# Row maxima moved into the score product as two more rows, through DRAM, in a fused vision kernel

**Profile.** The page is one execution under the profiler, slowest core; times in us unless marked ns, Lnnn a source line. Parts: engine busy times, 40 slices in busy tenths (PEclk is TensorE's granted clock), DMA queues, the critical chain, the costliest instruction groups (busy, mean ns, idle before and its releaser), DMA issues.

```text
span 295.7 us, 6337 instructions
## 1 busy us (share of the span) xinstructions
PE 280.9 (95%) x2336; PEld 217.6 (74%) x2336; DVE 205.6 (70%) x394; ACT 173.1 (59%) x330; POOL 146.2 (49%) x286
## 2 busy tenths in 40 slices
PE   5999797999998999999999999999999999999996
PEld 5776666686876666666666665667988898989985
DVE  7759888458989788888898887626936724632323
ACT  2456977665432787767777686866434353435450
POOL 7894489111100127684658675086679389400000
PEclk9999799799999999999999999999999999999999
DMA  6967758996989705657670000000001100200202
GB/s 201 307 198 245 160 189 254 186 278 209 284 261 337 288 3 154 182 185 249 173 202 4 2 2 1 2 3 0 2 0 39 36 0 0 74 0 0 73 0 71
DMA packets 27310, 35.90 MB, mean 121 GB/s; under 512 B 5184, under 2 KB 16272, under 8 KB 27280
## 3 DMA queue, kind: packets, MB, share of 16 engines
q1 hardware_dynamic: 27184, 35.43, 40.2%
q10 hardware_dynamic: 96, 0.07, 0.1%
HBM read 24.42 MB, written 10.49 MB: 118 GB/s over the span
## 4 chain that ended last, share of the span: by engine, by line
PE 69%; DVE 10%; ACT 6%; issue 5%; POOL 4%; DMA 3%; ACTq 1%; SPq 1%; DVEq 0%; POOLq 0%
PE bank L1227 35%; PE bank L1355 9%; PE bank L1307 8%; PE bank L1330 4%; DVE negmax L925 4%; PE bank L1335 4%; PE bank L1373 3%; DMA halo_x<-in_x 2%; PE bank L1244 2%; PE bank L1365 2%; PE bank L1381 1%; ACTq L401 1%; POOL rstd L639 1%; ACT hid L1101 1%; ACT absd L1104 1%
## 5 line engine op out<-in xcount | busy, mean ns | idle before, releaser
L925 DVE TENSOR_REDUCE negmax<-bank 128x2 f32<-128x512 f32 x128 | 82.0, 683 | 6.9 <-PE bank L1307 6.5
L1137 ACT ACTIVATE probs<-bank 128x512 f32<-128x512 f32 x128 | 66.3, 602 | 30.6 <-PE bank L1335 30.6
L979 DVE TENSOR_TENSOR y_l<-yf,y_h 128x512 fp32r<-128x512 f32 x32 | 24.2, 755 | 38.6 <-ACT yf L1163 38.4
L1160 ACT ACTIVATE y_h<-bank,b1col 128x512 fp32r<-128x512 f32 x32 | 22.0, 689 | 47.7 <-PE bank L1227 47.6
L1227 PE MATMUL bank<-w_h,y_h 128*128 128x256 f32 x128 | 36.8, 288 | 0.4 <-DVE osb L987 0.4
L1227 PE MATMUL bank<-w_l,y_h 128*128 128x256 f32 x128 | 36.2, 282 | 0.0
L1227 PE MATMUL bank<-w_h,y_l 128*128 128x256 f32 x128 | 36.1, 282 | 0.0
L1355 PE MATMUL bank<-probs,vals 128*32 128x256 f32 x512 | 34.3, 385 | 0.0
L1307 PE MATMUL bank<-ks,qs 48*128 48x256 f32 x256 | 32.1, 328 | 1.8 <-DVE negmax L925 0.9
L1307 PEld LDWEIGHTS bank<-ks,qs 48*128 48x128 f32 x256 | 19.3, 184 | 15.9 <-DVE negmax L925 7.6
L1330 PE MATMUL bank<-negrow,pick 48*128 48x512 f32 x128 | 26.1, 403 | 0.6 <-DVE pick L1026 0.6
(11 more groups left out here) (164 smaller groups left out, 602.7 us busy)
## 6 DMA issues: line engine op xcount, KB each, us to landing
xr<-in_x SPq DMA_DIRECT2D x8, 768.0 KB, 7.4
qs<-qk_parts SPq DMA_DIRECT2D x48, 128.0 KB, 3.1
ks<-qk_parts SPq DMA_DIRECT2D x48, 128.0 KB, 3.3
qk_parts<-qk_h SPq DMA_DIRECT2D x16, 256.0 KB, 3.2
qk_parts<-qk_l SPq DMA_DIRECT2D x16, 256.0 KB, 3.5
wraw<-in_L_ffn_fc_q SPq DMA_DIRECT2D x4, 512.0 KB, 4.6
wscale<-in_L_ffn_fc_scales SPq DMA_DIRECT2D x4, 512.0 KB, 7.2
out<-osb SPq DMA_DIRECT2D x16, 128.0 KB, 1.8
```

The costliest lines, as they stand in the source:

```text
L925: eng.tensor_reduce(negmax[:, b % 2, u, v], entry_bank(key)[:, :].rearrange("p (t k) -> p t k", t=NT), AX.X, ALU.max, negate=True).then_in ...
L979: eng.tensor_tensor(y_l[:, p % 2, f], yf[:, n % 2], y_h[:, p % 2, f].bitcast(fp32), ALU.subtract).then_inc(s_y, 1)
L1137: eng.activation(probs[:, n % PBUF], p2[n % 4][:, :], ACT.Exp).then_inc(s_exp, 1)
L1160: eng.activation(y_h[:, p % 2, f], src, ACT.Silu, bias=b1col[:, f:f + 1])
```

**Starting point.**

| | before |
|---|---|
| median of 2 runs | 295.6 us (295.22 to 295.98) |
| profiled execution: its time, its span | 297.5 us, 295.7 us |
| PE busy | 280.9 us (95%) |
| DVE busy | 205.6 us (70%) |
| ACT busy | 173.1 us (59%) |
| POOL busy | 146.2 us (49%) |
| first exponential of the slots begins | 94.29 us |
| last exponential of the slots ends | about 198.9 us |

**Computes.**

```python
gray  = einsum('bchw,c->bhw', x, (0.2989, 0.587, 0.114))        # x: 8 x 3 x 256 x 256
h     = abs(conv(gray, scharr)).sum(axis=1) / 2                 # 8 x 256 tokens x 256
z     = layernorm(h)
q, k, v = z@Wq + bq, z@Wk + bk, z@Wv + bv                       # 16 heads of 16
q, k  = einsum('bnhe,ei->bnhi', q, Wp), einsum('bnhe,ei->bnhi', k, Wp)
h     = h + softmax(q k^T / sqrt(16)) v                         # 8 images x 16 heads, 256 x 256 scores
f     = layernorm(h)                                            # then, inside the block, again with gamma, beta
h     = h + (f + 0.5 * (silu(layernorm2(f) @ w1 + b1) @ w2 + b2))  # w1, w2 from integers and scales
return h
```

**Patch.** Maxima as two rows of the stacks.

The stacks grow from 48 to 50 partitions: on the side of the keys two rows of ones, loaded once for each buffer; on the side of the queries the high and low part of the negated maxima, stored to DRAM and loaded into the two rows for each image and half of its heads. The product with `pick` and its preparation on DVE go. The two heads of a slot lie in one tile of two banks, and one exponential reads both. The lead of the scores by query grows from 10 to 12 slots, with the two more heads' work behind the projections of the last pair. The loads of q and k use 8 transfers instead of 12 for the same bytes. POOL splits the maxima one slot sooner, takes attention sums one slot later, and makes its weights on even slots alone.

```diff
-    AHEAD = 10
+    AHEAD = 12
-    PBUF = 11
-    OBUF = 6
+    PBUF = 12
+    PARTS = 2
+    STACK = SPLIT + PARTS
+    OBUF = 7
+    LOADS = 8
...
-                   ("qkv", 3, 0): 6, ("qkv", 3, 1): 7, ("qkv", 3, 3): 8, ("qkv", 3, 4): 9}
-        NEG_AT = {("qkv", 2, 5): 0}
+                   ("qkv", 3, 0): 6, ("qkv", 3, 1): 7, ("qkv", 3, 2): 8, ("qkv", 3, 3): 9, ("qkv", 3, 4): 10, ("qkv", 3, 5): 11}
+        NEG_AT = {("qkv", 2, 5): 0, ("qkv", 3, 3): 1}
...
-            if s == 1:
-                return (0, 1)
-            if i in (3, 7) and b + 1 < B:
+            if s >= 0 and i in (1, 5) and b + 1 < B:
                 return (b + 1, i // 4)
...
+            def stack_ones(r):
+                eng.wait_ge(s_ones[0], 1)
+                for v in range(2):
+                    first = HALF * v + SPLIT
+                    eng.dma_start(ks[first:first + PARTS, r].rearrange("p u (b n) -> p (u b) n", n=N).bitcast(fp32),
+                                  ones[:].unsqueeze(1).broadcast_to([PARTS, 2 * UNITS, N])).then_inc(s_ones[1 + r], 16)
+
+            def store_max(b, half):
+                eng.wait_ge(s_neg, 2 * b + half + 1)
+                eng.dma_start(neg_dram[b, half], negrow[0:MROWS, half].bitcast(fp32)).then_inc(s_negst[half], 16)
+
+            def load_max(b, half):
+                r, c = (b // 2) % 2, (b % 2) * N
+                eng.wait_ge(s_negst[half], 16 * (b + 1))
+                for v in range(2):
+                    first = HALF * v + SPLIT
+                    src = neg_dram[b, half, HALF * v:HALF * v + 4 * PARTS].rearrange("(a u) n -> a u n", a=PARTS)
+                    eng.dma_start(qs[first:first + PARTS, r, 4 * half:4 * half + 4, c:c + N].bitcast(fp32), src).then_inc(s_maxrow[half], 16)
...
             stored(1, 1)
-            for k in range(12):
+            for k in range(LOADS):
+                if k == 2:
+                    store_max(0, 0)
+                if k == 5:
+                    load_max(0, 0)
                 load_qk(1, 1, k)
             for i in range(4):
                 store_qk(3, i)
+            store_max(0, 1)
...
-            for part in range(4):
+            for part in range(2):
                 load_ffn(0, part)
+            load_max(0, 1)
+            for part in range(2, 4):
+                load_ffn(0, part)
 
             for s in range(SLOTS):
+                if neg_after(s - 1):
+                    store_max(*neg_after(s - 1))
+                if neg_after(s - 3):
+                    load_max(*neg_after(s - 3))
...
-            def exp_head(n):
-                eng.wait_ge(s_p2, n // 2 + 1)
+            def exp_slot(s):
+                n = 2 * s
+                eng.wait_ge(s_p2, s + 1)
...
-                eng.activation(probs[:, n % PBUF], p2[n % 4][:, :], ACT.Exp).then_inc(s_exp, 1)
+                eng.activation(probs[:, n % PBUF:n % PBUF + 2].rearrange("p v n -> p (v n)"), p2[s % 2][:].rearrange("p v n -> p (v n)"),
+                               ACT.Exp).then_inc(s_exp, 1)
...
-            eng.wait_ge(s_ident, 1)
-            link(eng.tensor_reduce(picked[:], ident[:].rearrange("p (v c r u) -> p u v c r", v=2, c=8, r=2)[:, :, :, 0], AX.XY, ALU.add))
-            eng.tensor_copy(pick[:], picked[:]).then_inc(s_pick, 1)
...
                 if u % 4 == 0:
-                    wait_drained(eng, ("neg", b, u // 4))
+                    eng.wait_ge(s_maxrow[u // 4], 32 * (b + 1))
...
-                for v in range(2):
-                    rows = slice(HALF * v, HALF * v + SPLIT)
-                    eng.matmul(p2[(n + v) % 4][:, :].rearrange("p (t n) -> p t n", t=NT), pick[rows, u % 4:u % 4 + 1].broadcast_to([SPLIT, P]),
-                               negrow[rows, u // 4].unsqueeze(1).broadcast_to([SPLIT, NT, N]), start=True, stop=False)
                 for t in range(NT):
                     for v in range(2):
-                        rows = slice(HALF * v, HALF * v + SPLIT)
-                        ins = eng.matmul(p2[(n + v) % 4][:, t * N:(t + 1) * N], ks[rows, r, u, c + t * P:c + (t + 1) * P],
-                                         qs[rows, r, u, c:c + N], start=False, stop=t == NT - 1)
+                        rows = slice(HALF * v, HALF * v + STACK)
+                        ins = eng.matmul(p2[s % 2][:, v, t * N:(t + 1) * N], ks[rows, r, u, c + t * P:c + (t + 1) * P],
+                                         qs[rows, r, u, c:c + N], start=True, stop=True)
...
-            spare = [s for s in range(10, SLOTS - 8) if s % 8 in (0, 2, 3, 4, 6, 7)]
+            spare = [s for s in range(8, SLOTS - 8) if s % 2 == 0]
```

More of the change, by code:

```diff
@@ L120, in vit_tower_kernel @@
     masks = at("masks", 141.25, [P, 3, HALF], fp32)
+    ones = at("ones", 142, [PARTS, N], fp32)
     qs = at("qs", 143, [P, 2, UNITS, COLS], fp32r)
@@ L143, in vit_tower_kernel @@
     probs = at("probs", 43, [P, PBUF, NT * N], fp32)
-    otr_b = at("otr_b", 65, [P, 2, N], fp32)
+    otr_b = at("otr_b", 135, [P, 3, N], fp32)
     otr_a = at("otr_a", 139, [P, 4, N], fp32)
@@ L158, in vit_tower_kernel @@
     nt_l = at("nt_l", 107, [P, 2, KE, COLS], fp32r)
-    yf = at("yf", 57, [P, 2, COLS], fp32)
-    osb = at("osb", 61, [P, 2, COLS], fp32)
+    yf = at("yf", 59, [P, 2, COLS], fp32)
+    osb = at("osb", 63, [P, 2, COLS], fp32)
     y_h = at("y_h", 143, [P, 2, FT, COLS], fp32r)
     y_l = at("y_l", 175, [P, 2, FT, COLS], fp32r)
-    qk_dram = nc.dram_tensor("qk_parts", [PAIRS, 2, 2, E, COLS], fp32).ap()
+    MROWS = HALF + 4 * PARTS
+    neg_dram = nc.dram_tensor("max_parts", [B, 2, MROWS, N], fp32).ap()
+    qk_dram = nc.dram_tensor("qk_parts", [PAIRS, 2, E, 2, COLS], fp32).ap()
     def norms_of(p):
@@ L176, in sem @@
             return ctx.enter_context(nc.semaphore(name))
-        bank = [ctx.enter_context(nc.psum_tensor(f"bank{r}", [P, COLS], fp32)) for r in range(8)]
-        p2 = bank[3:7]
-        av = bank[7]
+        bank = [ctx.enter_context(nc.psum_tensor(f"bank{r}", [P, COLS], fp32)) for r in range(3)]
+        p2 = [ctx.enter_context(nc.psum_tensor(f"slot{r}", [P, 2, COLS], fp32)) for r in range(2)]
+        bank += [p2[r][:, v] for r in range(2) for v in range(2)]
+        av = ctx.enter_context(nc.psum_tensor("av", [P, COLS], fp32))
+        bank.append(av)
         s_scharr = sem("scharr_loaded")
@@ L197, in vit_tower_kernel @@
         s_border = sem("gray_borders_zeroed")
-        s_pick = sem("pick_ready")
+        s_ones = [sem("ones_ready"), sem("ones_stacked0"), sem("ones_stacked1")]
+        s_negst = [sem("max_rows_stored0"), sem("max_rows_stored1")]
+        s_maxrow = [sem("max_rows_stacked0"), sem("max_rows_stacked1")]
         s_band = sem("band_ready")
@@ L320, in out_after @@
             b, i = s // UNITS - 1, s % UNITS
-            if b >= 0 and i in ((3, 5) if b < B - 1 else (3, 4)):
-                return (b, i // 4 if b == B - 1 else (i - 3) // 2)
+            if b >= 0 and i in ((3, 7) if b < B - 1 else (3, 4)):
+                return (b, i // 4)
         END = SLOTS + 5
@@ L426, in store_qk @@
                 for part, src in enumerate((qk_h, qk_l)):
-                    eng.dma_start(qk_dram[p, op, part, m * P:(m + 1) * P, :], src[:, i, :].bitcast(fp32)).then_inc(s_store[i], 16)
+                    eng.dma_start(qk_dram[p, op, m * P:(m + 1) * P, (1 - part, part)[op], :], src[:, i, :].bitcast(fp32)).then_inc(s_store[i], 16)
             def load_qk(p, m, k):
                 r = p % 2
-                op, slot, v = k // 6, k // 2 % 3, k % 2
-                part = ((0, 1, 0), (0, 0, 1))[op][slot]
+                op, v = k // 4, k % 2
@@ L434, in load_qk @@
                 dst = (qs, ks)[op]
-                first = HALF * v + slot
-                src = qk_dram[p, op, part, m * P:(m + 1) * P, :].rearrange("(u v d) t -> v d u t", v=2, d=D)[v]
-                eng.dma_start(dst[first:first + SPLIT - 2:3, r, m * 4:(m + 1) * 4, :].bitcast(fp32), src).then_inc(s_load[r][m], 16)
+                rows = qk_dram[p, op, m * P:(m + 1) * P]
+                if k // 2 % 2 == 0:
+                    first, last = HALF * v, HALF * v + 2 * D
+                    src = rows.rearrange("(u v d) a t -> v (d a) u t", v=2, d=D)[v]
+                else:
+                    first, last = HALF * v + 2 * D, HALF * v + 3 * D
+                    src = rows[:, 1 - op].rearrange("(u v d) t -> v d u t", v=2, d=D)[v]
@@ new lines, in load_qk @@
+                eng.dma_start(dst[first:last, r, m * 4:(m + 1) * 4, :].bitcast(fp32), src).then_inc(s_load[r][m], 16)
+            def stack_ones(r):
[4 more added lines that the diff above has]
+                                  ones[:].unsqueeze(1).broadcast_to([PARTS, 2 * UNITS, N])).then_inc(s_ones[1 + r], 16)
@@ L487, in _ @@
                 stored(0, m)
-                for k in range(12):
+                for k in range(LOADS):
                     load_qk(0, m, k)
+            stack_ones(0)
             for i in range(4):
@@ L496, in _ @@
             eng.wait_ge(s_wvready, 1)
+            stack_ones(1)
             stored(1, 0)
```

(79 more changed lines are left out.)

2 lines of the change are left out of this document (removed).

**Forecast.** PE was taken as the bound in the slots, with DVE setting the pace after the change. The terms -6.7 - 3.0 + 2 - 0.5 gave -8.2 us, so 287.4 us, range 281.5 to 292.5.

**After the run.** Run time went up by 1.6%.

The changed kernel takes 302.5 us (median; 298.2 to 307.5) beside 295.9 us before, 2.2% more. The ratio is given as 1.0157 (95% interval 1.0111 to 1.0203) because ratios, here and in the experiments, leave out executions over 1.5% above the fastest of their kernel, which are more than half of those of the changed one. The forecast was 287.4 us.

What follows compares the result with a forecast made beforehand.

Steps and rivals of the forecast that it cites:

- PE is the bound in the slots, so 0.41 us a slot of product is time: In the slots PE, busy 31.7 of 32 us, sets the pace; dropping the product saves 0.41 us a slot, 3.3 in eight.
- Eight slots at 12.2 us: While maxima are reduced, DVE sets the pace and eight slots fall from 13.23 to 12.2 us, saving 6.7 us over 52 slots.
- The maxima's way starts some six slots ahead, which should hide it: In the slots, the maxima's trip through DRAM starts some six slots early, so it should cost no time.
- 3.0 us in the last 12 slots: In the last 12 slots DVE has little to do; ACT limits the saving to about 0.25 us a slot, 3.0 us.
- 2 us lost in the projections, half a microsecond regained: Two more slots of scores in the projections cost 2 us; dropping the selecting column's preparation at the slots' start regains 0.5.
- The way to the other side: Rows of maxima arrive late behind large transfers; PE stands 1 us at each of 16 halves: about 302 us; slower 0.04.
- the lost 6.7 us: The saving forecast for the 52 slots in which maxima are reduced, 6.7 us, taken as lost if rows come late.

**Why the prediction was wrong.**

The kernel got slower by some 2% (302.5 us beside 295.9; 287.4 was forecast, with 281.5 to 292.5 as the range). The main cause has two halves. What the change takes away was not on the path: with the product alone left out, the kernel before took 295.7 us beside 296.7. What the change adds costs time in two places: the first 16 slots take 31.7 us in its profile instead of 25.5, at a granted clock of 0.73 instead of 1.00, and PE waits 6.8 us for keys that come behind a later load of weights. The first half is shown by a run, and so is the load of weights, by 3.6 us in a kernel close to the changed one; why the first slots are slow is in part open. With the load of weights put right and the transfers of ones cut by partition (300.0 us), the first 16 slots still take 6.5 us more than before, while the end of the slots gains 3.4.

- **"PE is the bound in the slots, so 0.41 us a slot of product is time" failed, and it is the step on which the forecast stood.** PE was busy for 31.7 of 32 us and that was read as a limit. With the product alone left out of the kernel before, and nothing else, PE's busy time fell by 3.7 us in 32, eight slots took 13.25 us instead of 13.23, and the whole 295.7 us beside 296.7 (ratio 0.9954, 0.9919 to 0.999). That shows the product off the path. What sets the pace is read from the waits and not shown by a run of its own: a hand-over between two engines. DVE must reduce a bank of scores before PE may refill it, there are three banks, and PE comes back to them only after values and transposes. In the changed kernel between 121 and 148 us PE waited 3.5 us for DVE's reductions and DVE 3.0 us for PE's scores, with neither busy over 87% from 120 to 152 us. By this reading the product filled a gap in PE that the hand-over leaves anyway. The profile of before held the sign: near the "full" PE, DVE idled 12% and PE's weight loads waited for DVE 13 times between 120 and 175 us. The Trainium skill (Perfetto Trace Analysis, Identifying the Most-Contended Engine) says that the busy share of matmuls is no good measure of how close PE is to its peak, and names the share of the peak's arithmetic and the busy share of the weight loads instead. The trace agrees: in those 32 us of the kernel before the weight loads were busy for 20.7 us, 65%.
- **"Eight slots at 12.2 us" failed with it.** They took 13.51 us, 0.28 more than before, because transposes now stand in each pair of slots. With the output's transposes grouped as before, a pair without any took 2.80 us and eight slots 13.24.
- **"The maxima's way starts some six slots ahead, which should hide it" failed in the first slots.** Undisturbed, the store of the rows takes 2.1 us (issued at 134.31, the load at 136.37 in the changed kernel). In the changed kernel with the ones cut by partition and the weights placed as before, the first store took 8.4 us among the loads of q and k and held up all that SP had to issue next; a later one took 5.9 us behind the first layer's weights (99.30 to 105.19), and the whole way 12.4 us from ACT's copy to PE, where six slots are 9.9 us. PE waited 3.6 us for the rows of slots 4 and 8, the clock fell to half around these waits, and slots 0 to 16 took 32.0 us instead of 25.5. But this is not the whole of that loss: in the profile of the changed kernel itself PE waited only 1.1 us for rows, with the ones cut alone 0.3 us, and slots 0 to 16 took 31.7 and 30.3 us, at a granted clock of 0.73 and 0.77. The attempt to take the trip away brought other waits with it (31.0 us, at 0.78). So the way was not hidden, but how much of the loss is its, and what makes the clock fall, stays open.
- **A second wait was not forecast at all.** POOL's weight steps on even slots come later, so the second layer's weights are loaded just before the last keys, which the longer lead wants two slots sooner. In the profiled execution PE waited 6.8 us for these keys. With the weights placed as before, on a kernel otherwise equal, 303.6 us became 300.0. On the changed kernel itself the median hardly moved (302.5 to 301.9), but none of four executions took more than 302.2 us, where eight of thirteen had.
- **"3.0 us in the last 12 slots" held as a number, and in part by luck:** 19.1 us became 15.7. The product, which was to give all of it, gave 1.4 us (in the kernel with it alone left out); the rest comes with other parts of the change that were not run apart.
- **"2 us lost in the projections, half a microsecond regained" can't be judged to a microsecond.** Slot 0 begins at 92.8 us instead of 94.3, with two more slots of scores already made. But the profile of the kernel before had a lower granted clock twice ahead of the slots, and executions of it at 1.00 throughout were some 2 us shorter; against those, slot 0 comes 0.4 to 0.9 us later (an estimate from the spans). A part that the sum left out is the larger loads. Alone in the kernel before they did not change the time measurably (ratio 0.9973, 0.9933 to 1.0012), but putting the small loads back into the changed kernel, with the weights as before, took it from 301.9 to 310.0 us.
- **The way to the other side was named**, late rows of maxima at about 302 us, but priced at 16 places; the runs show two places, a fall of the clock, and the keys. Its terms don't add up to 302 either: 16 us and the lost 6.7 us on top of 287.4 are 310.1. That the measured time is near 302 is luck.

Two causes that looked likely fell: the larger loads, and the transfers of ones into two partitions (added alone to a kernel with the larger loads, ratio to the kernel before 1.0022 beside 0.9973 without them, with overlapping intervals; cut by partition in the changed kernel, 303.6 us and no gain). Open are how much of the loss the rows of maxima would give back if they came in time, and what the longer lead does by itself.

**What to carry to other kernels.**

A PE that is busy all the time may still have slack: before work is taken from it, look for waits on a buffer that another engine hands back, and ask whether the work stands in that wait. Leaving the work out, in one run, prices it better than its busy time does. A short transfer on a new path has the latency of the queue that it joins: put its deadline beside the largest transfer that can stand ahead of it, in the first rounds above all. Before two profiles are compared stretch by stretch, compare the granted clock in the stretch: 2 us of a difference here were the clock's and not the change's.

**What the runs showed of the hardware.**

A transfer into two partitions lands in two shares: in the trace the 32 KB loads of ones into two partitions show two late landings each (after one at the issue), where loads into 16 or 32 partitions show 16. Of the 32 shares of each pair of stores that follow, the last six spread over some 2 us, and over some 4 us with twice as many such loads; without them, over 0.5 to 1.2 us. Cut into transfers of one partition, each landed in 16 shares, and the spread was 0.7 to 1.5 us. The Trainium skill (DMA: Bandwidth & Descriptors, Why a DMA increments its semaphore by 16 and not by 1) says that the number of DMA engines a transfer uses is the largest up to 16 that divides the slowest dimension, other than those of size 1, of both sides; the two shares agree.

Larger transfers were cheaper to issue, but landed no sooner: 8 loads of 128 and 256 KB were issued in 3.9 us where 12 loads of 128 KB, the same bytes, took 7.6 us; from the first issue to the last landing they took 10.6 and 10.4 us.

Exponentials of 1,024 columns, issued back to back, take 0.97 us each (1.94 for two) where two of 512 take 1.03 (2.06 for four): joining them saved 0.06 us a slot.
